# Chunks 1 to 5 of a graph layer and a state-space block written out in a row instead of looped

**Profile.** One profiled execution on the slowest core, in us unless ns is written; L12 is line 12 of the kernel. 1 busy time (PEld: TensorE's weight loads), 2 busy tenths in 40 slices (PEclk: granted clock), 3 DMA queues, 4 the chain that ended last, 5 costly groups with the idle time before them and its releaser, 6 DMA issues.

```text
span 2448.7 us, 39774 instructions
## 1 busy us (share of the span) xinstructions
PE 1944.9 (79%) x9256; PEld 1294.8 (53%) x9256; DVE 2199.4 (90%) x2532; ACT 1295.2 (53%) x2284; POOL 1675.4 (68%) x1394
## 2 busy tenths in 40 slices
PE   6998766988798869896989789886989676766666
PEld 5776524564565545553655455644555343434444
DVE  5688308999999989998999899999999999999997
ACT  0111146656565647555665656565656575556442
POOL 1111128878787869777887878786877797788763
PEclk9999988999899979997999889998999798878667
DMA  8999574771467235742666147714673045211110
GB/s 311 395 412 415 184 179 129 190 206 44 140 178 214 77 113 157 198 140 63 168 192 175 61 137 205 200 44 129 179 212 91 31 105 127 53 31 43 35 35 13
DMA packets 235426, 368.04 MB, mean 150 GB/s; under 512 B 27520, under 2 KB 147968, under 8 KB 230560
## 3 DMA queue, kind: packets, MB, share of 16 engines
q1 hardware_dynamic: 221088, 344.00, 47.4%
q10 hardware_dynamic: 14080, 21.24, 2.5%
HBM read 339.70 MB, written 25.44 MB: 149 GB/s over the span
## 4 chain that ended last, share of the span: by engine, by line
POOL 35%; issue 33%; DVE 6%; PE 2%; POOLq 1%; ACT 1%; DVEq 0%; ACTq 0%
POOL big L505 29%; POOL big L495 3%; DVE yT L1185 3%; POOL big L488 2%; DVE big L1175 2%; PE bank_t L956 1%; POOLq L504 1%; POOL xo L482 1%; PE bank_d L973 1%; ACT decay L672 0%; PE bank_a L927 0%; POOL big L490 0%; PE bank_g L875 0%; DVE big L1194 0%; POOL rstd L475 0%
## 5 line engine op out<-in xcount | busy, mean ns | idle before, releaser
L505 POOL TENSOR_TENSOR big<-big,bcast 128x512 f32<-128x512 f32 x1024 | 1299.7, 1279 | 424.3 <-DVE big L1175 417.9
L1175 DVE TENSOR_TENSOR_SCAN big<-decay,state,big 128x512 f32<-128x512 f32 x1024 | 1304.5, 1274 | 84.9 <-ACT decay L672 61.4
L672 ACT ACTIVATE decay<-big,amat 128x512 f32<-128x512 f32 x1024 | 704.1, 690 | 809.6 <-DVE big L1175 801.6
L956 PE MATMUL bank_t<-ident,big 128*128 128x128 f32 x4096 | 746.6, 312 | 413.0 <-DVE yT L1185 397.5
L956 PEld LDWEIGHTS bank_t<-ident,big 128*128 128x128 f32 x4096 | 512.6, 156 | 882.8 <-DVE yT L1185 712.6
L1185 DVE SCALAR_TENSOR_TENSOR yT<-bank_t,ccol,yT 128x512 f32<-128x512 f32 x1024 | 743.3, 726 | 1.7 <-PE bank_t L956 1.3
L875 PE MATMUL bank_g<-big,adj_r 128*128 128x256 f32 x1536 | 389.3, 388 | 0.0
L875 PEld LDWEIGHTS bank_g<-big,adj_r 128*128 128x128 f32 x1536 | 280.1, 195 | 52.9 <-issue 26.2
L902 PE MATMUL bank_a<-xlnT,win_c 128*128 (+1 forms) x512 | 291.4, 658 | 2.7 <-ACT big L612 1.7
L495 POOL TENSOR_TENSOR big<-big,th 128x512 f32<-128x512 f32 x128 | 163.1, 1274 | 52.5 <-ACT th L614 52.5
L467 POOL TENSOR_TENSOR ud<-ud,mhalf 128x1 f32<-128x1 f32 x32 | 17.6, 551 | 224.0 <-DVE ud L1112 224.0
(11 more groups left out here) (105 smaller groups left out, 1580.2 us busy)
## 6 DMA issues: line engine op xcount, KB each, us to landing
big<-in_adj SPq DMA_DIRECT2D x32, 2048.0 KB, 9.1
bcast<-b_scratch SPq DMA_DIRECT2D x256, 256.0 KB, 3.7
taps<-pre_scratch SPq DMA_DIRECT2D x228, 256.0 KB, 5.2
adj_r<-in_adjT SPq DMA_DIRECT2D x384, 128.0 KB, 3.0
big<-xw_scratch SPq DMA_DIRECT2D x384, 128.0 KB, 3.6
pre_scratch<-upre ACTq DMA_DIRECT2D x56, 256.0 KB, 5.2
adj_r<-in_adjT SPq DMA_DIRECT2D x32, 256.0 KB, 8.3
taps<-in_adjT SPq DMA_DIRECT2D x32, 256.0 KB, 9.1
```

What stands on the lines that cost most here:

```text
L505: nc.gpsimd.tensor_tensor(drive[:, unit % DRV_SLOTS, :], du[:, g * G + q, :], bcast[:, s % B_SLOTS, :], ALU.mult).then_inc(drive_ready, 1)
L672: nc.scalar.activation(decay[unit % DEC_SLOTS][:], delta[:, g * G + q, :], ACT.Exp, scale=amat[:, g * G + q, s:s + 1]).then_inc(decay_read ...
L956: mm = nc.tensor.transpose(bank_t[b % T_BANKS][:, q * P:(q + 1) * P], hbuf[:, s % 2, q, b * P:(b + 1) * P], ident[:])
L1175: nc.vector.tensor_tensor_scan(hbuf[:, s % 2, q, :], decay[unit % DEC_SLOTS][:], drive[:, unit % DRV_SLOTS, :], state[:, s, g * G + q:g * ...
```

**Timings so far.**

- time, median of 3: 2450.97 us (2450.26 to 2450.98)
- the profiled execution's own time: 2450.53 us
- its span, first to last instruction: 2448.7 us
- VectorE busy: 2199.4 us, 90%
- TensorE busy: 1944.9 us, 79%
- GpSimd busy: 1675.4 us, 68%
- ScalarE busy: 1295.2 us, 53%

**Reference program.**

```python
def _L0_gnn_ref(x, adj, W, b):
    a = adj + jnp.eye(adj.shape[0], dtype=adj.dtype)
    d = jnp.sum(a, axis=1) ** (-0.5)
    a_norm = d[:, None] * a * d[None, :]
    return jax.nn.relu((a_norm @ x) @ W.T + b)

def _mamba(...):                       # u, z of [tokens, 1024]; 16 states per channel
...
    def step(h, ins):
        d_t, B_t, C_t, u_t = ins
        dA = jnp.exp(d_t[..., None] * A)
        h = dA * h + (d_t * u_t)[..., None] * B_t[:, None, :]
        y_t = jnp.einsum('bds,bs->bd', h, C_t)
        return (h, y_t)
...
x = x + _L0_gnn_ref(_layernorm(x), adj, ...)      # x: 4096 x 256, adj: 4096 x 4096
x = x + _L0_ffn_ref(_layernorm(x)[None], ...)[0]  # fc1, _mamba, fc2
```

**Modification.** The loop over chunks 1 to 5 becomes a Python loop on every engine (on GpSimd, the loop over chunks 1 to 6), so that each chunk has its own instructions and `k` is a constant in them. The order of the work, the buffers and the semaphores stay as they are. The same edit as on TensorE and VectorE stands on ScalarE.

```diff
@@ SyncE
-            with sp.Fori(1, NCH - 2) as k:
+            for k in range(1, NCH - 2):
                 chunk(k)
@@ GpSimd
-            with pool.Fori(1, NCH - 1) as k:
+            for k in range(1, NCH - 1):
                 chunk(k)
@@ TensorE
-            with pe.Fori(1, NCH - 2) as k:
-                a.enter(k - 1)
-                d.enter(k - 1)
+            for k in range(1, NCH - 2):
                 chunk(k)
-                a.leave(NCH - 3)
-                d.leave(NCH - 3)
@@ VectorE
-            with dve.Fori(1, NCH - 2) as k:
-                d.enter(k - 1)
-                me.enter(k - 1)
+            for k in range(1, NCH - 2):
                 chunk(k)
-                d.leave(NCH - 3)
-                me.leave(NCH - 3)
```

More of the change, by code:

```diff
@@ L772, in _ @@
             chunk(0, first=True)
-            with act.Fori(1, NCH - 2) as k:
-                a.enter(k - 1)
-                me.enter(k - 1)
+            for k in range(1, NCH - 2):
                 chunk(k)
-                a.leave(NCH - 3)
-                me.leave(NCH - 3)
             chunk(NCH - 2, pre=False)
```

**Estimate beforehand.** The prediction took VectorE to bound the kernel from about 370 us on. It took the four gaps off, 2450.97 - 18.1 = 2432.9 us, and forecast 2433 us, with a range of 2429 to 2441 us.

**After the run.** New time over old: 0.9915, so faster.

The kernel after takes 2430.87 us (median of 5 runs, 2429.26 to 2431.68) against 2450.98 us for the kernel before in the same comparison (2450.26 to 2456.5). The ratio is 0.9915, with a 95% interval of 0.9903 to 0.9927: 20.1 us less. The forecast was 2433 us, with a range of 2429 to 2441 us. The profiled execution has a span of 2429.8 us against 2448.7 us, 18.9 us less.

A forecast was written before the change was run, and what follows sets the result against it.

The forecast's parts named there:

- the four gaps of 18.1 us: On VectorE at the turns of the chunk loop: four idle gaps, 18.1 us in all, would go when written out.
- The jumps of the other engines: On the engines other than VectorE: their loop jumps go too, but sat in slack; no size was given.
- The decay's waits: VectorE's waits for the decay, 28.5 us in 39 times, come from the order of ScalarE's work and stay.
- The small return that was feared: In the decay's waits: a little of the gain may return, because ScalarE no longer catches up during the gap.
- The way to a slower kernel: Written-out chunks: fetching instructions beside other transfers stalls VectorE, two 5.1 us stalls per chunk, about 2484 us; chance of slower 0.03.

**Why the prediction was right.**

- **The main cause: VectorE's own jump back in its loop.** The forecast took the four gaps of 18.1 us on VectorE, which bounds the kernel, for the four jumps of a loop of five passes, and took them off. The gaps are gone, and the profiled span is 18.9 us shorter. Beside a kernel before of 2452.2 us, the kernel with the loop put back on VectorE alone took 2456.07 us and had four gaps of 23.8 us in all. With VectorE alone written out it took 2433.2 us. With a loop of two passes of two chunks it had one jump, one gap of 6.1 us, and took 2436.04 us. Gaps and time go with the number of VectorE's jumps.
- **What VectorE waits for there is its next instructions.** The engine's queue ran the jump at 881.0 us, one instruction at 884.2 us and the next at 887.6 us, with nothing to wait for in between; VectorE had work in hand until 882.97 us, so that 6.6 us of silence became 5.09 us of idle time. With VectorE alone looped, each of the two silences at the first jump holds one instruction transfer, and the kernel after has none in that stretch. Eight idle instructions ahead of the loop, which only move the loop's first instruction along, took away the second of the two silences: the next instruction came at 884.5 us, the gap fell from 5.09 to 1.44 us, and the kernel took 2443.89 us with all its loops in place, against 2452.2 us. The Trainium skill's page Runtime: NRT & Kernel Launch, section Instruction fetch mechanics, says that an engine holds two blocks of instructions, that it reads ahead only in a straight line, and that a jump to a place outside them has to wait for the target's block; by that, a head at the very end of a block needs two blocks, one after the other, and these runs agree, with 3.2 and 3.4 us for the two. That the head sat at the end of a block is inferred from the second silence and its transfer, and from its going when the head moved; no run showed the addresses.
- **The jumps of the other engines sat in slack.** That was argued and holds within the intervals: with the other four engines still looped, 13.4 us of stalls on TensorE came with a time 2.3 us above that of the kernel after, and the two intervals of the ratio to the kernel before overlap (0.9911 to 0.9949 and 0.9903 to 0.9927). It is no rule for every case: with all loops kept and VectorE's head moved, VectorE waited 3.9 us for TensorE and GpSimd in the stretches behind the turns, where the kernel before had 0.9 us.
- **The decay's waits stay.** They did, 28.5 us before and 27.5 us after. The small return that was feared, since ScalarE no longer catches up during the gaps, did not come.
- **The size.** The forecast's 18.1 us stands against 20.1 us between the medians, with an interval of about 18 to 24 us, and 18.9 us between the spans. The 0.8 us beyond the gaps are within the other small waits.
- **The way to a slower kernel** was that the longer program would bring in more instructions beside the other transfers. The instruction queues of the page moved less instead: 1.36 + 1.43 = 2.79 MB before, 1.13 + 0.67 = 1.80 MB after. The shorter looped program moved more, so its chunks were brought in again pass after pass, and a looped chunk had more instructions, the register operations of its waits and addresses: 39774 in the profile before, 31272 after. VectorE shows no wait that ends in issue in the written-out chunks.

**What to carry to other kernels.**

Look for the engine that bounds the kernel at the turns of its loop: a wait that ends in issue, as often as the loop jumps back, is the price of the jump, and it is worth taking off only on that engine. A long body written out costs nothing here while instructions come in ahead of use; if the loop has to stay, more work in a pass divides the number of jumps, and where the queue shows two silences after a jump, moving the loop's head by a few instructions can take away one.

**What the runs showed of the hardware that was not expected.**

- A jump's price hangs on where the loop's head lies in the code: 1.4 us or 5.1 us of idle VectorE for the same loop, eight instructions apart. The Trainium skill's page Advanced Engine Details and Errata, section Control Flow Timing, gives about 108 ns for a compare-and-branch; the trace shows 73 ns for that instruction itself, and that measurement decides here, so the price is in what follows it.
- The price grew when the other engines had no loops: four gaps of 23.8 us against 18.1 us. From 877 to 882 us, around the first jump, the share of busy transfers was 0.75 with only VectorE looped and 0.32 in the kernel before, where SyncE, which issues the loads, was itself held by a jump from 876.0 to 879.1 us. But from 882 to 887 us the shares were 0.78 and 0.73, and the second silence grew all the same, from 3.4 to 4.0 us. That the instructions wait behind the loads can then be at most a part of it; the cause stays open.
- A short loop jumps for next to nothing. The set-up's loop on VectorE jumps back seven times, with fifty instructions in a pass. At its last jump the queue of the kernel before reads:

```profile
L1099 DVEq COMPARE_BRANCH  x1: 56/56/56, 233.4 to 233.4; - x1
L1099 DVEq FUSED_REGOPS  x1: 74/74/74, 233.7 to 233.7; - x1
```

The body goes on 0.3 us after the jump, against about 3 us in the loop over the chunks, whose pass has 1131 instructions. From 100 to 255 us, while this loop jumps five times, the DMA view has no row of instruction transfers at all: the short body was not brought in again.
